# A recurrent cell: the state's increments are added to sums kept in PSUM, the softmax's shift comes from a bf16 product, and the gates' sum goes ahead of the candidate's

**Profile.** The page is one execution under the profiler, slowest core; times in us unless marked ns, Lnnn a source line. Parts: engine busy times, 40 slices in busy tenths (PEclk is TensorE's granted clock), DMA queues, the critical chain, the costliest instruction groups (busy, mean ns, idle before and its releaser), DMA issues. The chain is left out here.

```text
span 4575.7 us, 82192 instructions
## 1 busy us (share of the span) xinstructions
PE 4041.4 (88%) x25247; PEld 2348.8 (51%) x25308; DVE 2805.4 (61%) x13508; ACT 2308.3 (50%) x6560; POOL 948.4 (21%) x4509
## 2 busy tenths in 40 slices
PE   7889999999999999999899999778888888888868
PEld 2367777777777777777733334322333333333222
DVE  3466666666666666666654454546666666666534
ACT  5355565555555555555533334214555555555423
POOL 0323333333333333333331000300000000100002
PEclk9999999999999999999999999758888888888879
DMA  0100000000000000000001000011111111111100
GB/s 9 56 2 2 2 2 2 2 2 2 2 2 2 2 2 2 2 2 2 6 31 37 1 1 1 22 57 45 45 57 45 57 57 45 57 52 49 33 30 5
DMA packets 48838, 94.48 MB, mean 21 GB/s; under 512 B 11296, under 2 KB 31792, under 8 KB 48144
## 3 DMA queue, kind: packets, MB, share of 16 engines
q1 hardware_dynamic: 48400, 89.22, 6.0%
HBM read 72.88 MB, written 15.39 MB: 19 GB/s over the span
## 5 line engine op out<-in xcount | busy, mean ns | idle before, releaser
L939 PE MATMUL ps<-g_h,w_p 128*128 128x128 f32 x4096 | 918.2, 306 | 0.0
L2280 ACT ACTIVATE t_ex<-ps 128x1024 f32<-128x1024 f32 (+1 forms) x480 | 471.8, 1021 | 571.8 <-PE ps L2227 558.1
L939 PEld LDWEIGHTS ps<-g_h,w_p 128*128 128x128 f32 x4096 | 616.7, 190 | 0.0
L935 PE MATMUL ps<-g_h,w_p 128*128 128x77 f32 x2048 | 456.5, 304 | 174.5 <-DVE g_h L1009 145.9
L2375 DVE TENSOR_REDUCE t_ncol<-ps 128x1 f32<-128x512 f32 x768 | 486.6, 685 | 154.6 <-PE ps L2200 154.0
L1005 DVE SCALAR_TENSOR_TENSOR g_used<-g_encg,g_e 128x77 f32<-128x77 f32 x3072 | 550.3, 230 | 0.0
L975 ACT ACTIVATE g_th<-ps 128x77 f32<-128x77 f32 x1024 | 241.4, 236 | 535.5 <-PE ps L935 535.5
L1051 POOL TENSOR_SCALAR g_z<-g_tzr 128x1 f32<-128x1 f32 x1024 | 194.7, 190 | 1363.0 <-ACT g_tzr L984 1363.0
L935 PEld LDWEIGHTS ps<-g_h,w_p 128*128 128x128 f32 x2048 | 304.5, 188 | 310.3 <-DVE g_h L1009 295.5
L956 PE MATMUL ps<-g_th,g_vrep 128*128 128x77 f32 x2048 | 456.6, 305 | 0.0
L1014 DVE TENSOR_REDUCE g_ntop<-ps 128x1 f32<-128x77 f32 x1024 | 244.1, 238 | 338.2 <-PE ps L956 337.3
(11 more groups left out here) (481 smaller groups left out, 6910.3 us busy)
## 6 DMA issues: line engine op xcount, KB each, us to landing
t_qst<-t_turn_q SPq DMA_DIRECT2D x288, 96.0 KB
t_kst<-t_turn_k SPq DMA_DIRECT2D x144, 96.0 KB
t_turn_q<-t_part SPq DMA_DIRECT2D x24, 384.0 KB, 2.5
t_turn_k<-t_part SPq DMA_DIRECT2D x12, 384.0 KB, 3.3
t_wf<-in_t_wf SPq DMA_DIRECT2D x6, 514.5 KB, 5.5
m_experts<-in_experts SPq DMA_DIRECT2D x1, 3072.0 KB, 12.7
t_wa<-in_t_wa SPq DMA_DIRECT2D x6, 448.0 KB, 3.4
t_wx<-in_t_wx SPq DMA_DIRECT2D x6, 448.0 KB, 4.2
```

The costliest lines, as they stand in the source:

```text
L935: M(att[c], w["att_h"], h[t % 2][:, c:c + 1].broadcast_to([P, S]), start=False, stop=True, skip_group_check=True).then_inc(*st.sem("att", c))
L939: return M(G[c][:, g], weights, h[t % 2][:, c:c + 1].broadcast_to([P, P]), start=False, stop=last, skip_group_check=True)
L2280: A(ex[0:kw, slot[pf, c, l, n]], ps[0:kw, at:at + 2], ACT.Exp, scale=SCALE).then_inc(*st.sem(f"{pf}e{n}", c))
```

**Timings so far.**

| what | value |
|---|---|
| median of three runs | 4579.9 us |
| the profiled execution | 4575.7 us span |
| TensorE busy from 400 to 1000 us (recurrence) | 548.36 of 600 us, granted clock 1.00 |
| VectorE busy in the same stretch | 412.12 us |
| ScalarE busy in the same stretch | 353.80 us |
| GpSimd busy in the same stretch | 201.94 us |
| maxima of scores from 1000 to 2000 us | 505, two to a step of the recurrence |
| VectorE's state update waiting for GpSimd, 1000 to 2000 us | 84.9 us, 293 times |

**Task.**

```python
def step(h, x_t):
    hid = jnp.broadcast_to(h[:, None, :], (Bn, Sn, Hn))
    combined = jnp.concatenate([hid, enc_hiddens], axis=2)
    score = jnp.tanh(jnp.einsum('bsk,kh->bsh', combined, W_att))
    score = jnp.einsum('bsh,h->bs', score, V_att[:, 0])
    attn = jax.nn.softmax(score, axis=-1)
    context = jnp.einsum('bs,bsh->bh', attn, enc_hiddens)
    inp = jnp.concatenate([x_t, context], axis=1)
    gz, gr, gh = jnp.split(inp @ Wi + b, 3, axis=1)
    rz, rr, rh = jnp.split(h @ Uh, 3, axis=1)
    z = jax.nn.sigmoid(gz + rz)
    r = jax.nn.sigmoid(gr + rr)
    hh = jnp.tanh(gh + r * rh)
    h_new = z * h + (1.0 - z) * hh
    return (h_new, h_new)
_, outs = jax.lax.scan(step, last_hidden, jnp.swapaxes(dec_seq, 0, 1))
```

**Change tried.** The kernel no longer writes the new state and multiplies it anew in each step. VectorE forms the state's increment `dh = (hh - h) * (1 - z)`, and TensorE multiplies the increment and adds it to the attention's sum and the gates' sums, which stay in PSUM for 128 steps (`SPAN`). The gates' sums have a column for each of the 128 steps, filled with the inputs' part once in 128 steps by f32 matmuls with the identity, and every increment is added to all columns. The candidate's own product has one more column (`plain`). GpSimd adds the increment to the state's history `hist`, and the history is added to the residual in one go after the loop. `rough`, a second score product in bf16 from the upper halves of tanh's f32 words, gives the shift of the softmax; the exponential still reads the f32 scores. TensorE forms both gates' sums ahead of the scores, and VectorE sums the two gates (`zr`) before it weighs the candidate (`hm`). The splits into bf16 parts ahead of the loop and beside it are gone.

```diff
-        gx = sb("gx", [P, B, T, 3])
+        gx = sb("gx", [P, B, 3, T])
...
-        gxs = sb("gxs", [P, 3, B, T, 3], BF16)
-        encs = sb("encs", [P, 3, B, S], BF16)
...
-        h = [sb(f"h{i}", [P, B]) for i in range(2)]
+        vrepb = sb("vrepb", [P, P], BF16)
+        hist = sb("hist", [P, B, T + 1])
+        dh = [sb(f"dh{i}", [P, B]) for i in range(2)]
...
+        SPAN = P
+        att = [ps[:, 4 * c, 0:S] for c in range(B)]
+        score = [ps[:, 4 * c + 1, 0:S] for c in range(B)]
+        rough = [ps[:, 4 * c + 3, 0:S] for c in range(B)]
+        upper = [th[:, c].bitcast(BF16).rearrange("p (s h) -> p s h", h=2)[:, :, 1] for c in range(B)]
+
+        gates = [ps[:, 4 * c + 2, 0:3 * SPAN].rearrange("p (g n) -> p g n", n=SPAN) for c in range(B)]
+        plain = [ps[:, 4 * c + 2, 3 * SPAN:3 * SPAN + 1] for c in range(B)]
+
+        st = Steps(k, "g", 2, pe="att rough score gates", act="tanh exp tzr cand",
+                   dve="top sinv r z zr hm in dh", pool="omz h")
+        summed = k.semaphore("g_summed")
         with nc.Block() as block:
             @block.tensor
             def _(pe):
                 M = nc.tensor.matmul
 
-                def open_att(c):
-                    for i in range(3):
-                        M(att[c], identb[:], encs[:, i, c], start=(i == 0), stop=False, skip_group_check=True)
+                def moved(c, t, n):
+
+                    a = hist[:, c, t:t + 1] if t % SPAN == 0 else dh[t % 2][:, c:c + 1]
+                    return a.broadcast_to([P, n])
 
                 def attend(c, t):
-                    if t:
-                        pe.wait_ge(*st.at("h", c, t - 1))
-                    M(att[c], w["att_h"], h[t % 2][:, c:c + 1].broadcast_to([P, S]), start=False, stop=True,
-                      skip_group_check=True).then_inc(*st.sem("att", c))
-
-                def recur(c, t, g, weights, last=False):
-                    return M(G[c][:, g], weights, h[t % 2][:, c:c + 1].broadcast_to([P, P]), start=False, stop=last,
+                    if t % SPAN == 0:
+                        if t:
+                            pe.wait_ge(*st.at("h", c, t - 1))
+                        M(att[c], k.ident[:], encp[:, c], start=True, stop=False, skip_group_check=True)
+                    else:
+                        pe.wait_ge(*st.at("dh", c, t - 1))
+                    M(att[c], w["att_h"], moved(c, t, S), start=False, stop=True, skip_group_check=True).then_inc(*st.sem("att", c))
+
+                def fill(c, t):
+                    for g in range(3):
+                        M(gates[c][:, g], k.ident[:], gx[:, c, g, t:t + SPAN], start=(g == 0), stop=False, skip_group_check=True)
+                    M(plain[c], k.ident[:], zero[:], start=False, stop=False, skip_group_check=True)
+
+                def recur(c, t, g):
+                    return M(gates[c][:, g], w["uh"][:, g * D:(g + 1) * D], moved(c, t, SPAN), start=False, stop=False,
                              skip_group_check=True)
 
-                def open_gates(c, t):
-                    if t and t % SLICE == 0 and c == 0:
-                        pe.wait_ge(sliced, SPLIT * (t // SLICE + 1))
-                    for i in range(3):
-                        M(G[c][:, :, 0], identb[:], gxs[:, i, c, t:t + 1].rearrange("p o g -> p (o g)"),
-                          start=(i == 0), stop=False, skip_group_check=True)
-                    recur(c, t, 1, w["uh"][:, D:2 * D])
-
-                def close_gates(c, t):
-                    recur(c, t, 0, w["uh"][:, 0:D])
-                    recur(c, t, 2, uhh[:], last=True).then_inc(*st.sem("gates", c))
+                def recur_candidate(c, t):
+                    M(ps[:, 4 * c + 2, 2 * SPAN:3 * SPAN + 1], uhh[:], moved(c, t, SPAN + 1), start=False, stop=True,
+                      skip_group_check=True).then_inc(*st.sem("gates", c))
 
                 def scores(c, t):
                     pe.wait_ge(*st.at("tanh", c, t))
-                    M(score[c], vrep[:], th[:, c], start=True, stop=True).then_inc(*st.sem("score", c))
-
-                for c in range(B):
-                    open_att(c)
+                    M(rough[c], vrepb[:], upper[c], start=True, stop=True, skip_group_check=True).then_inc(*st.sem("rough", c))
+                    M(score[c], vrep[:], th[:, c], start=True, stop=True, skip_group_check=True).then_inc(*st.sem("score", c))
+
                 for t in range(T):
                     for c in range(B):
                         attend(c, t)
-                        open_gates(c, t)
+                        if t % SPAN == 0:
+                            fill(c, t)
+                        recur(c, t, 1)
+                        recur(c, t, 0)
                         scores(c, t)
-                        close_gates(c, t)
-                        if t + 1 < T:
-                            open_att(c)
+                        recur_candidate(c, t)
 
             @block.scalar
             def _(act):
@@ -975,6 +962,7 @@
                     A(th[:, c], att[c], ACT.Tanh).then_inc(*st.sem("tanh", c))
 
                 def exp(c, t):
+                    act.wait_ge(*st.at("score", c, t))
                     act.wait_ge(*st.at("top", c, t))
                     A(e[:, c], score[c], ACT.Exp, bias=ntop[:, c:c + 1], accum_out=esum[:, c:c + 1])\
                         .then_inc(*st.sem("exp", c))
@@ -984,7 +972,7 @@
                     A(tzr[:, c], zr[:, c], ACT.Tanh, scale=0.5).then_inc(*st.sem("tzr", c))
                     act.wait_ge(*st.at("in", c, t))
                     act.wait_ge(*st.at("tzr", c, t))
-                    A(hh[:, c:c + 1], G[c][:, 2, 1:2], ACT.Tanh, bias=hin[:, c:c + 1], scale=tzr[:, c, 1:2])\
+                    A(hh[:, c:c + 1], plain[c], ACT.Tanh, bias=hin[:, c:c + 1], scale=tzr[:, c, 1:2])\
                         .then_inc(*st.sem("cand", c))
 
                 for t in range(T):
@@ -1010,27 +998,28 @@
                         .then_inc(*st.sem(name, c))
 
                 def top(c, t):
-                    dve.wait_ge(*st.at("score", c, t))
-                    V.tensor_reduce(ntop[:, c:c + 1], score[c], AX, ALU.max, negate=True).then_inc(*st.sem("top", c))
+                    dve.wait_ge(*st.at("rough", c, t))
+                    V.tensor_reduce(ntop[:, c:c + 1], rough[c], AX, ALU.max, negate=True).then_inc(*st.sem("top", c))
 
                 def mix(c, t):
                     dve.wait_ge(*st.at("exp", c, t))
                     V.reciprocal(sinv[:, c:c + 1], esum[:, c:c + 1]).then_inc(*st.sem("sinv", c))
                     weigh("r", 1, c)
                     weigh("z", 0, c)
-                    weigh("hm", 2, c)
                     dve.wait_ge(*st.at("gates", c, t))
                     dve.wait_ge(*st.at("z", c, t))
-                    fma("zr", c, zr[:, c], mac[:, c, 0:2], sinv[:, c:c + 1], G[c][:, 0:2, 0])
+                    fma("zr", c, zr[:, c], mac[:, c, 0:2], sinv[:, c:c + 1], gates[c][:, 0:2, t % SPAN])
+                    weigh("hm", 2, c)
                     dve.wait_ge(*st.at("hm", c, t))
-                    fma("in", c, hin[:, c:c + 1], mac[:, c, 2:3], sinv[:, c:c + 1], G[c][:, 2, 0:1])
+                    fma("in", c, hin[:, c:c + 1], mac[:, c, 2:3], sinv[:, c:c + 1], gates[c][:, 2, t % SPAN:t % SPAN + 1])
 
                 def update(c, t):
-                    if t >= 2:
-                        dve.wait_ge(*st.at("saved", c, t - 2))
-                    dve.wait_ge(*st.at("zh", c, t))
+                    if t:
+                        dve.wait_ge(*st.at("h", c, t - 1))
+                    dve.wait_ge(*st.at("omz", c, t))
                     dve.wait_ge(*st.at("cand", c, t))
-                    fma("h", c, h[1 - t % 2][:, c:c + 1], hh[:, c:c + 1], omz[:, c:c + 1], zh[:, c:c + 1])
+                    V.scalar_tensor_tensor(out=dh[1 - t % 2][:, c:c + 1], in0=hh[:, c:c + 1], scalar=hist[:, c, t:t + 1],
+                                           in1=omz[:, c:c + 1], op0=ALU.subtract, op1=ALU.mult).then_inc(*st.sem("dh", c))
 
                 for t in range(T):
                     if t:
@@ -1043,40 +1032,28 @@
                     update(0, t)
                 mix(1, T - 1)
                 update(1, T - 1)
+                for c in range(B):
+                    dve.wait_ge(*st.at("h", c, T - 1))
+                    V.tensor_tensor(k.x[:, c], k.x[:, c], hist[:, c, 1:T + 1], ALU.add).then_inc(summed, 1)
+                dve.wait_ge(summed, B)
 
             @block.gpsimd
             def _(pool):
-                def factors(c, t):
+                def factor(c, t):
                     pool.wait_ge(*st.at("tzr", c, t))
-                    nc.gpsimd.tensor_scalar(z1[:, c:c + 1], tzr[:, c, 0:1], 0.5, 0.5, ALU.mult, ALU.add).then_inc(*st.sem("z1", c))
                     nc.gpsimd.tensor_scalar(omz[:, c:c + 1], tzr[:, c, 0:1], -0.5, 0.5, ALU.mult, ALU.add).then_inc(*st.sem("omz", c))
-                    pool.wait_ge(*st.at("z1", c, t))
```

(68 more changed lines are left out.)

**Estimate beforehand.** The prediction took each lane's own chain of waits, 3.96 us a step, as the bound. Its terms, 0.17 + 0.15 - 0.08 - 0.03, gave 0.21 us a step, about 108 us over 512 steps: 4,470 us, range 4,380 to 4,535.

**After the run.** Change in run time: -0.46%.

The changed kernel takes 4561.3 us (median of five runs, 4555.23 to 4568.62) against 4581.4 us for the kernel before in the same comparison: a ratio of 0.9954, 95% interval 0.9939 to 0.9969. It is 20 us faster, where 110 us had been forecast.

A forecast was written before the change was run, and what follows sets the result against it.

The forecast's parts named there:

- one lane's chain of handovers between engines: In the recurrence, each of two lanes follows its own waits, 3.96 us a step for 512 steps; no engine sets the pace.
- the order: Candidate's weighted sum placed behind the gates' sum in the recurrence: candidate starts about 0.08 us later a step.
- less room for the two lanes in the queues: In-order engine queues in the recurrence: the shorter step leaves the lanes less room, a loss of perhaps 0.03 us a step.
- the bf16 product: Score product to exponential: the maximum starts about 0.25 us earlier, the exponential still needs f32 scores; gain near 0.15 us.
- the rival, a lane's own chain: Waits rearranged in the changed kernel: each lane's own waits hold the step, falling to 3.66 to 3.80 us; no chance given.
- The prediction's own way to a slower kernel: Deferred candidate sum holds VectorE's queue against the other lane's maximum: 0.3 us added a step, near 4,630 us; slower 0.04.
- The update's link: Candidate to state's update: no more wait for GpSimd, only the candidate and 0.04 us of handover; about 0.17 us goes.
- the refills and the final addition: Outside the steady step: four refills and the final addition cost about the same as the setup's splits that go.

**Why the prediction was wrong.**

The prediction had the direction, and a gain more than five times too large: 110 us (4579.9 to 4470) against 20 measured. It took a step for one lane's chain of handovers between engines. That holds for the kernel before, whose step of 3.947 us has almost no wait for the other lane in it: its exponential started 0.03 us after the maximum's end, its update 0.09 us after GpSimd's last factor. The changed kernel's step is set by a ring through both lanes.

**The main cause: the gates' sum ahead of the candidate's was a loss that took most of the gain.** With the old order of these two sums put back, and nothing else changed, the kernel took 4470.3 us, 91 us less than the changed kernel and 111 us less than the kernel before. (That this is the forecast's own number is chance: the forecast had a cost of the order in it.) The prediction counted the order as 0.08 us a step, once, on one lane's chain; it cost 0.15 us of the steady step (3.858 against 3.708), 77 us in 512 steps, and 14 us more in irregular steps. This is the term that failed. The trace shows 0.11 on the way from the reciprocal to the candidate (1.240 instead of 1.130 us), as the gates' sum was no earlier than before (0.582 us after the reciprocal in both) and the candidate then waited for a weighing, the reading of its accumulator, and its own sum. That is only the first part of the loss.

**The second part is a ring that the prediction had priced at 0.03 us,** as less room for the two lanes in the queues. The candidate of one lane stands in ScalarE's queue ahead of the other lane's exponential, which starts 0.251 us behind it at the earliest. From an exponential to its own candidate it was 1.678 us, and 2 x (1.678 + 0.251) = 3.858 us is exactly the step that the changed kernel showed; in 97% of the lane steps the exponential started within 0.26 us of the other lane's candidate. In this ring the order counts twice a step, once in each lane, and what the bf16 product gives is in part waited away. Two runs show the ring against the rival, a lane's own chain. With waits rearranged so that the update started 0.11 us earlier after the candidate, the step stayed at 3.866 us, and the maximum lost the same 0.11 us in VectorE's queue. With these waits and the old order together, the ring fell to 2 x 1.817, the step to 3.634, and the time to 4432.9 us, 117 us below the same waits with the new order. The step fell by 0.232 us, twice the 0.115 by which the candidate came earlier. With the old order alone the lanes' own chains of about 3.69 us were longer than the ring (2 x 1.827, 3.65), and only 0.15 was seen.

The prediction's own way to a slower kernel was another queue: the late sum of one lane holding VectorE against the other lane's maximum, for 0.3 us a step. That wait is in the trace, as the maximum starts 0.13 us after that sum in 97% of the lane steps, but it puts only 0.02 us between the bf16 product and the maximum (0.270 against 0.246 with the old order). The way round through VectorE's queue is also the shorter one: 1.428 us from an exponential to its lane's late sum, 0.132 to the other lane's maximum and the 0.333 that the exponential needs behind it where nothing else holds it are 1.893, against 1.929 through ScalarE's queue.

**The update's link was half as good as forecast.** The prediction took the wait for GpSimd as 0.17 us of gain, on a handover of 0.04 us from the candidate's end. The update started 0.492 us after the candidate, 0.14 after its end, so the gain was 0.076. Where the same signal was listed first among the waits, and one wait fewer stood there, the link took 0.386 us; so the missing 0.10 was in the list of waits, not in the work. The Trainium skill's page "Perfetto Trace Analysis", section "DVE / Act Engine Instruction", says that an instruction stands in a wait queue until its semaphores are met, and that a signal reaches other engines only after the end that the profile reports. The trace agrees that there is such a remainder, 0.03 us in the shortest case (the candidate's sum ends at 1002.64, the candidate starts at 1002.67); the further 0.10 belongs to the list of waits of this kernel. Mended alone, this link gave the steady step nothing, as it is not on the ring.

Nor is the 0.076 the increment's own gain in the changed kernel. The kernel before with the new order alone had the same link of 0.493 us, as its candidate came so late that GpSimd was no longer the last. The changed kernel without its bf16 product, which differs from that one by the increments, by TensorE's new order and by a second wait ahead of the exponential, was even slower (4670.1 against 4602.8 us). With the old order the increment does shorten the link, from 0.568 to 0.483.

**The bf16 product was sized about right, and partly wasted.** Forecast was 0.15 us. From the first product to the exponential it took 0.756 us before and 0.639 after, 0.117 less; with the old order 0.580, 0.176 less. So about 0.06 us went into waiting behind the other lane. Without the bf16 product the changed kernel took 4670.1 us, 109 us more; of the two parts that were undone alone, this one pays and the order costs.

**The steady sum then closes, as a count of links.** The prediction's 0.17 + 0.15 - 0.08 - 0.03 = 0.21 became 0.076 + 0.117 - 0.110 + 0.006 (the small links) = 0.089 us a step, 45.6 us over 512 steps. These are not what each part is worth, since the waits of the ring are spread among them.

**Nearly half of that was lost again outside the steady step.** The prediction let the refills and the final addition cancel against the splits that went. From first to last tanh the kernel before took 2027.7 us, 9 us more than 511.5 steady steps; the changed kernel took 2003.4 us, 30 us more than its own. Three parts of these 21 us are seen in the trace. The three refills inside the loop (the columns for the next 128 steps) delay the steps around them by about 2.3 us each; in the timeline of the changed kernel, ScalarE waits 1.14 us for TensorE, and TensorE fills for 0.9 us ahead of the scores:

```profile
754.90 0.88 PE L930 MATMUL ps<-g_gx,ident 128*128 128x128 f32 x6
...
755.10 0.24 ACT L962 ACTIVATE g_th<-ps 128x77 f32<-128x77 f32 x1 [1.14 <-PE ps L926]
...
756.29 0.20 PE L943 MATMUL ps<-g_th,g_vrepb 128*128 128x77 bf16 x1
```

TensorE, busy 465 of 600 us where it had been busy 548, fell to a granted clock of 0.50 (1.2 of 2.4 GHz) for 3.4 us six times inside the loop, where it had never done so before the change; with three more bf16 matmuls in each lane step the six were gone, the loop's excess fell from 30 to 25 us, and the kernel took 4553.2 us, 8 us less at intervals that overlap. With the old order put back there was no such stretch in the loop either, without added matmuls. The Trainium skill's page "TensorE: Matmul & The Clock Gate", Part 1, says that the clock gate's setting is binary, at these two levels. The trace agrees: its stretches show 1.00 and 0.50 and nothing between. The remaining 9 us or so are small delays of 0.1 to 0.4 us, most of which come back every 64 steps; the kernel before has them too, but fewer (three against eight in 64 steps). What makes them was not tried.

**What to carry to other kernels.**

Where lanes share in-order queues, add up each lane's own chain and also every ring that passes from one lane to the other through a queue, and take the longer; a link on the ring counts once for each lane, a link off it counts nothing as long as the ring is the longer. Work that is put off to let something else start earlier must be followed to its next reader: here the gates' sum was no earlier, and the candidate's sum became the last signal to arrive. When a change has several parts, undo each alone: one part took away 91 of the 111 us that the others gave together.

**What the runs showed of the hardware that had not been expected.**

- An instruction's start after its last signal depended on where that signal stood in its list of waits. Listed last of two, the maximum's end was passed on to the exponential in 0.10 us (0.333 us from start to start), as the only wait in 0.03 (0.273). For the update, the candidate's end was passed on in 0.14 us as the last of three and in 0.03 as the first of two. In these two cases the number of waits changed with the place. The candidate had two waits in every kernel: the end of its sum, listed first, was passed on in 0.035 us; the end of the gates' tanh, listed last and from ScalarE itself, in 0.094 us, where the old order made it the later signal.
- ScalarE started the exponential no sooner than 0.25 us after the candidate's start in any run, while the candidate itself is shown as 0.35 us: the interval in the queue, not the shown duration, is what the ring is made of.
- TensorE fell to the half clock inside a loop that never left it idle for long: in the 7 us ahead of the stretch at 1052.4 us it was busy for 5.17 us, and from 1000 to 2000 us its matmuls never waited for the increment longer than 0.9 us. In the kernel without the bf16 product 22 stretches of the loop, of 3.4 to 13.7 us, were at the half clock, 96 us in all.
